# A two-layer attention and mixture-of-experts kernel: key sums of the second attention taken by TensorE, routing places by the eight largest, one register load per block, output rows fetched ahead of weights

### What is the reference?

```python
x = x + jnp.tanh(g_xattn[0]) * _L0_xattn_ref(_layernorm(x), ctx_2048, ...)
x = x + jnp.tanh(g_ffn[0]) * _L0_ffn_ref(_layernorm(x), ...)
x = x + jnp.tanh(g_xattn[1]) * _L1_xattn_ref(_layernorm(x), ctx_2048, ctx_2048)
x = x + jnp.tanh(g_ffn[1]) * _L1_ffn_ref(_layernorm(x), ...)
```

```python
qk = jnp.einsum('bdm,bdn->bmn', qh, kh) * scale      # 8 heads of 32
sm = jax.nn.softmax(qk, axis=-1)
ret = jnp.einsum('bmn,bcn->bcm', sm, vh)
...
scores = jax.nn.sigmoid(x @ gate_w)
topk_w, topk_i = jax.lax.top_k(scores, TOP_K)        # 6 of 32 experts
```

### What does the change do?

Everything computed stays the same; how and when changes in eight places.

1. Attention 1: the exponentials stay unscaled. `attend1` has eight more matmuls per tile, with a block of ones as weights, that give each key sum beside the product; `tile_out1` takes the reciprocal of that 128 x 256 part of PSUM and multiplies. `a1sum`, `inverse_sum1` and POOL's `normalize1` are gone. Every piece of the routing comes one to three steps earlier in the loop, and the units 2 and 3 are finished in it rather than in FFN 1's head; POOL issues the 48 scatters in one row.
2. `choose0` has three adds and one maximum over six pair sums for eight maximum and minimum operations; `place` has MAX8 on masked positions in place of the comparison, product and sum over 8 places (`eq`, `prod`, `posf`, 128 x 512 each).
3. The pieces put into attention 0's loop stand at other steps (projection 7 for 9, scores 13 for 17, choice 17 to 22 for 22 to 26, places 23, 24, 27, 28 for 27, 29), and in FFN 0's head up to three steps earlier.
4. `goes_to` is in three parts, one per block, for the group of four blocks after the current one.
5. PE loads one register per block, after `gate_up` of the block before.
6. SP loads the rows of layer 0 first, and then all weights of layer 1. `y2` has four buffers, the fourth in `xs`.
7. `routed_sum` adds halves in place, and POOL does the first two levels of tiles from 2 on in layer 0 and the first level of odd tiles in layer 1.
8. `choose1` has fewer operations.

```diff
-XS_RING, Y_RING, Y2_RING, IDX = 8, 4, 3, 4
+XS_RING, Y_RING, Y2_RING, IDX = 8, 4, 4, 4
...
-                sp.wait_ge(cf["g_ps"], LAST[0])
-                for first in range(0, 8, 4):
-                    tiles_in(1, first, 4, cw["gu1"])
-                sp.wait_ge(cf["x_sh"], NT)
-                shared_in(1)
                 layer_out(0)
                 for t in range(NT):
                     sums_in(0, t)
-                    if 2 <= t < 6:
-                        tiles_in(1, 4 * t, 4, cw["gu1"])
+                shared_in(1)
+                for first in range(0, TILES[1], 4):
+                    tiles_in(1, first, 4, cw["gu1"])
...
-                def experts_of(layer, b):
-
-                    n = min(IDX, BLOCKS[layer] - b)
-                    _, experts = nc.values_load_multi_w_load_instructions(
-                        tab[0:1, 1, b:b + n], engines=(mybir.EngineType.PE,), min_val=0, max_val=EXPERTS - 1)
-                    return experts
+                def expert_in(q):
+
+                    layer, _, b, _ = units[q]
+                    if b == 0:
+                        pe.wait_ge(cp["tab"], layer + 1)
+                    _, of_block[q] = nc.values_load_multi_w_load_instructions(
+                        tab[0:1, 1, b:b + 1], engines=(mybir.EngineType.PE,), min_val=0, max_val=EXPERTS - 1)
...
                     if q < end:
                         gate_up(q)
+                    if q + 1 < end and routed(q + 1):
+                        expert_in(q + 1)
...
+                    for k in range(2):
+                        for j in range(PER_TILE):
+                            last = pe.matmul(bank(0)[j * HD1:(j + 1) * HD1, D:2 * D], ones[:, 0:HD1],
                                              a1pT[t % 2][:, j, k, :], start=k == 0, stop=k == 1, skip_group_check=True)
...
-                        step(dve.tensor_tensor(prod_, eq_, over_places(pos[:, :, :]), ALU.mult))
-                        step(dve.tensor_reduce(posf[:, :, 0:k], prod_, AX.X, ALU.add))
-                        dve.tensor_copy(posi[:, here, 0:k], posf[:, :, 0:k]).then_inc(cp["placed"], 1)
+                        step(dve.tensor_tensor(pos[:, :, :], pos[:, :, :], mask[:, here, :], ALU.mult))
+                    else:
+                        pick_first(pos, posf, 2)
+                        dve.tensor_scalar(posi[:, here, 0:k], posf[:, :, 0:k], 1.0, None, ALU.subtract).then_inc(cp["placed"], 1)
...
-                    if layer == 0 and t >= 2:
-                        k = k // 2
-                        dve.wait_ge(cf["half"], t - 1)
+                    if pooled(layer, t):
+                        dve.wait_ge(cf["half"], sum(1 for i in range(layer * NT + t + 1) if pooled(i // NT, i % NT)))
                     else:
                         dve.wait_ge(*y2_landed(layer, t))
-                    step(dve.tensor_reduce(acc[:, t % 2, :], y2[:, t % Y2_RING, 0:k * D].rearrange("p (k d) -> p d k", k=k),
-                                           AX.X, ALU.add))
+                        step(dve.tensor_tensor(y[:, 0:n], y[:, 0:n], y[:, n:2 * n], ALU.add))
+                    if layer == 1:
+                        step(dve.tensor_tensor(y[:, D:2 * D], y[:, D:2 * D], y[:, 2 * D:3 * D], ALU.add))
+                    elif not pooled(layer, t):
+                        step(dve.tensor_tensor(y[:, 0:2 * D], y[:, 0:2 * D], y[:, 2 * D:4 * D], ALU.add))
+                    step(dve.tensor_tensor(acc[:, t % 2, :], y[:, 0:D], y[:, D:2 * D], ALU.add))
                     dve.tensor_tensor(x[:, t, :], x[:, t, :], acc[:, t % 2, :], ALU.add).then_inc(cf["sum"], 1)
...
-                def inverse_sum1(n):
-
-                    dve.wait_ge(cx["exp"], n + 1)
-                    if n >= A1_RING:
-                        dve.wait_ge(cx["p"], n - A1_RING + 1)
-                    dve.reciprocal(a1rs[:, n % A1_RING, :], a1sum[:, n % A1_RING, :]).then_inc(cx["rs"], 1)
...
-                    dve.scalar_tensor_tensor(x[:, t, :], bank(0)[:, 0:D], tgate[:, 1:2], x[:, t, :], ALU.mult,
-                                             ALU.add).then_inc(cx["x"], 1)
+                    step(dve.reciprocal(inv1[:, :], bank(0)[:, D:2 * D]))
+                    dve.scalar_tensor_tensor(inv1[:, :], bank(0)[:, 0:D], tgate[:, 1:2], inv1[:, :], ALU.mult,
+                                             ALU.mult).then_inc(cx["out"], 1)
+                    dve.wait_ge(cx["out"], t + 1)
+                    dve.tensor_tensor(x[:, t, :], x[:, t, :], inv1[:, :], ALU.add).then_inc(cx["x"], 1)
```

More of the change, by code:

```diff
@@ L1350, in choose0 @@
[L1350 to L1357 removed]
+                        four = sf.rearrange("p t (g i) -> p (t g) i", g=GROUPS)
@@ L1402, in place @@
                                                mask[:, here, :].rearrange(flat), 0.0, ALU.mult, ALU.add)
-                        step(dve.tensor_tensor(wgt[:, :, :], mask[:, here, :], score[:, :, :], ALU.mult))
-                        dve.tensor_tensor(kq[:, :, :], kx[:, :, :], mask[:, here, :], ALU.mult)
+                        sc = masked[:, :, 0:EXPERTS] if layer else score[:, :, :]
+                        step(dve.tensor_tensor(wgt[:, :, :], mask[:, here, :], sc, ALU.mult))
                         dve.tensor_tensor(xaug[:, here, D:D + EXPERTS], kx[:, :, :],
@@ new lines, in goes_to @@
+                    if part == 0:
+                        step(dve.tensor_tensor(own[:, 0:n, :], expert_no[:, :].unsqueeze(1).to_broadcast([P, n, EXPERTS]),
+                                               block_expert[:, blocks].unsqueeze(2).to_broadcast([P, n, EXPERTS]),
+                                               ALU.is_equal))
+                    elif part == 1:
+                        for i in range(b, b + n):
+                            dve.wait_ge(xs_in[i % XS_RING], 16 * ring_turn(layer, i, XS_RING))
+                        step(dve.tensor_tensor(both[:, 0:n, :, :], xs[:, slots, D:].rearrange("p n (c e) -> p n c e", c=2),
+                                               own[:, 0:n, :].unsqueeze(2).to_broadcast([P, n, 2, EXPERTS]), ALU.mult))
+                    else:
+                        if ring_turn(layer, b, XS_RING) > 1:
+                            dve.wait_ge(cf["y_sb"], done_before(layer, b + n - 1, XS_RING))
+                        step(dve.tensor_reduce(dot[:, slots, :], both[:, 0:n, :, :], AX.X, ALU.add))
+                        step(dve.copy_predicated(idxf[:, blocks], filled[:, blocks], dot[:, slots, 0]))
+                        for i in range(b, b + n):
+                            earlier = ring_turn(layer, i, Y_RING) - 2
+                            if earlier > 0:
+                                dve.wait_ge(y_out[i % Y_RING], 16 * earlier)
+                        dve.tensor_copy(idxi[:, slots], idxf[:, blocks]).then_inc(cf["idx"], n)
```

362 lines of the change are left out of this document (152 added, 210 removed).

### What did one profiled run look like?

One profiled execution on the slowest core, in us unless ns is written; L12 is line 12 of the kernel. 1 busy time (PEld: TensorE's weight loads), 2 busy tenths in 40 slices (PEclk: granted clock), 3 DMA queues, 4 the chain that ended last, 5 costly groups with the idle time before them and its releaser, 6 DMA issues.

```text
span 983.2 us, 19955 instructions
## 1 busy us (share of the span) xinstructions
PE 730.5 (74%) x5595; PEld 540.4 (55%) x5595; DVE 584.4 (59%) x1344; ACT 444.1 (45%) x1057; POOL 500.0 (51%) x579
## 2 busy tenths in 40 slices
PE   5638777677776875999999999435587649998940
PEld 4625445445454663777777777323355537777730
DVE  5997878968878372444444444275665615454538
ACT  4536787566674211444444444224462105555630
POOL 4433676588887632333333333235558754555530
PEclk9867778576585897999999999756776879999985
DMA  8905999799998875666666666682006435555546
GB/s 278 340 1 105 182 171 158 131 218 205 194 185 172 255 245 168 199 193 205 189 203 184 203 186 188 223 345 106 1 2 191 165 121 162 187 161 186 172 159 203
DMA packets 221971, 175.49 MB, mean 178 GB/s; under 512 B 146586, under 2 KB 200810, under 8 KB 220842
## 3 DMA queue, kind: packets, MB, share of 16 engines
q1 hardware_dynamic: 207866, 132.52, 53.3%
q0 software_dynamic: 13728, 41.17, 11.6%
q10 hardware_dynamic: 272, 0.52, 0.1%
HBM read 87.92 MB, written 52.69 MB: 143 GB/s over the span
## 4 chain that ended last, share of the span: by engine, by line
POOL 26%; issue 24%; PE 15%; DVE 11%; DMA 9%; ACT 5%; SPq 0%; POOLq 0%; DVEq 0%; ACTq 0%
POOL y_dram L1690 12%; POOL xs_dram L1680 6%; DMA pT<-p 6%; ACT e L1156 5%; DVE acc L1545 4%; POOL p L1667 4%; PE psum L993 4%; PE psum L1026 3%; DVE nmax L1297 2%; POOL W L1706 2%; PE psum L982 1%; PE psum L956 1%; PE psum L860 1%; POOL W L1698 1%; DMA W<-y_dram 1%
## 5 line engine op out<-in xcount | busy, mean ns | idle before, releaser
L1690 POOL DMA_INDIRECT y_dram<-ybuf,idxi x174 | 166.9, 959 | 232.2 <-ACT ybuf L1205 225.3
L1493 DVE COPY hT<-psum 88x256 f32<-88x256 f32 (+2 forms) x214 | 74.3, 347 | 241.4 <-PE psum L1005 241.2
L993 PE MATMUL psum<-W,xTs 128*128 x696 | 195.6, 404 | 10.9 <-issue 6.5
L1156 ACT ACTIVATE e<-psum,nmax 128x1024 f32<-128x1024 f32 x128 | 142.5, 1113 | 75.8 <-POOL p L1667 44.2
L1297 DVE TENSOR_REDUCE nmax<-psum 128x1 f32<-128x1024 f32 x128 | 153.0, 1220 | 35.9 <-PE psum L860 23.6
L1667 POOL TENSOR_SCALAR p<-e 128x1024 f16<-128x1024 f32 x128 | 134.5, 1051 | 74.8 <-ACT e L1156 50.3
L860 PE MATMUL psum<-kstack,qstack 128*128 128x512 bf16 x256 | 108.9, 521 | 46.7 <-ACT e L1156 43.0
L1680 POOL DMA_INDIRECT xs_dram<-xaug,posi x112 | 110.1, 983 | 49.2 <-issue 33.2
L993 PEld LDWEIGHTS psum<-W,xTs 128*128 128x128 f32 x696 | 115.0, 191 | 36.0 <-issue 16.0
L1195 ACT ACTIVATE sg<-psum 128x176 f32<-128x176 f32 (+2 forms) x214 | 60.9, 285 | 149.1 <-PE psum L993 83.5
L1205 ACT ACTIVATE ybuf<-psum,dot 128x256 f32<-128x256 f32 x174 | 82.4, 474 | 101.0 <-PE psum L1026 100.6
(11 more groups left out here) (238 smaller groups left out, 1221.5 us busy)
## 6 DMA issues: line engine op xcount, KB each, us to landing
xs<-xs_dram SPq DMA_DIRECT2D x174, 160.0 KB, 3.2
W<-in_wffn SPq DMA_DIRECT2D x17, 1024.0 KB, 6.9
xs_dram<-zeros SPq DMA_DIRECT2D x2, 5120.0 KB, 25.5
oT<-in_wffn SPq DMA_DIRECT2D x96, 88.0 KB
osb_v<-in_wffn SPq DMA_DIRECT2D x94, 88.0 KB
W<-y_dram SPq DMA_DIRECT2D x8, 1024.0 KB, 6.5
W<-y_dram SPq DMA_DIRECT2D x8, 768.0 KB, 4.5
W<-in_wffn SPq DMA_DIRECT2D x4, 768.0 KB
```

The lines of the kernel that those rows point to most:

```text
L993: last = pe.matmul(out, xTs[:, n % 2, k, :], Wv[layer][:, k, :, :, bass.DynSlice(of_block[q], 1), :], start=k == 0, stop=k == KD - 1)
L1156: act.activation(e[:, s % 2, :], bank(s_bank(s), 2), ACT.Exp, bias=nmax[:, s % S_RING:s % S_RING + 1], accum_out=esum[:, t, head:head + 1] ...
L1690: pool.indirect_dma_start(y_dram[layer][:, :], bass.IndirectOffsetOnAxis(idxi[:, slot:slot + 1], 0), ybuf[:, b % Y_RING, :], None).then_in ...
```

### How long did it take before?

| | |
|---|---|
| median of 3 runs | 984.89 us (984.3 to 984.92) |
| the profiled execution's own time | 984.9 us |
| its span in the trace | 983.2 us |
| PE, DVE, ACT, POOL busy | 74%, 59%, 45%, 51% of the span |
| attention 0 and what is ahead of it | to about 325 us |
| FFN 0, head and routed blocks | to 628 us |
| sums of layer 0 and attention 1 | to about 750 us, its scatters to 803 us |
| FFN 1, routed blocks | 812 to 949 us |
| last sums and store | to 983 us |
| load of a block's rows, issue to landing | 3.2 us (median of 174) |

### Faster or slower?

The kernel now needs 3.7% less time.

The changed kernel takes 947.81 us in the median of 4 runs (946.74 to 950.9), the kernel before 984.9 on the same chip: a ratio of 0.963, 95% interval 0.9606 to 0.9653. It is 37 us faster where 52 were forecast, so the time is 15 us above the number. It lies inside the 915 to 954 us outside of which the prediction left 0.2, above the 925 to 940 to which it gave 0.45, and near the totals of the rivals (a) and (c), 949 and 945. The profiled execution took 946.74 us, its span is 945.0.

The account below looks back on a forecast made before the run. No engine was taken to bound the whole; each stage was read for the wait that ends last. Terms -8 - 5 + 2.5 - 6 - 22 - 2.5 - 6 - 5 = -52 from 984.9 gave 932.9 us, range 925 to 940 (chance 0.45).

Parts of the forecast that it names:

- (a): Rival: attention 1 stays bound by PE at half clock, or by DVE and POOL excluding each other; total 949, chance 0.17.
- (c): Rival: attention 0 gives nothing as POOL sets its pace, and SP's rows hold FFN 0 in several groups; 945, chance 0.12.
- Attention 0: Term: shorter choice and place operations in smaller portions take back 8 of ACT's 29.4 us waiting for DVE; -8 us.
- FFN 0's head: Term: pieces at earlier steps end the last place near 351, so POOL's scatters start sooner; -5 us.
- Blocks of FFN 0: Term: DVE stalls about 4.8 us once for block 7's rows, half covered by two blocks in flight; +2.5 us.
- Between the layers: Term: rows loaded ahead of weights speed the scatter's landing (-3.5), sums in halves -1.3 per tile; -6 us.
- Attention 1: Term: without POOL's scaling, DVE bounds at 4.0 us per step and the first scatter comes earlier; -22 us.
- Scatters of layer 1: Term: 48 scatters with 2 norms of 1.5 us take 64 us instead of 66.2; -2.5 us.
- FFN 1: Term: one register load per block gives 1.57 us per block against 1.665, and `goes_to` is split; -6 us.
- Last sums: Term: halves on DVE with POOL helping odd tiles; -4 if all in series, 9 to 10 earlier side by side; -5 us.
- The end of the program: Stretch from the start of the very last addition to the end of the span; no change forecast, 0 us.

Follow-up runs that it names:

- e8: Changed kernel with the pieces in attention 0's loop put back at their old steps, new operations kept: 951.73 us, ratio 0.9667.
- e1: Changed kernel with `goes_to` in one piece at the group's own first block again, in FFN 0 alone: 941.26 us, ratio 0.9528.
- e4: Changed kernel with POOL's share of layer 1's last sums given back to DVE: 942.02 us, ratio 0.9571.
- e6: Kernel before, with SP's order alone changed (rows of layer 0 first, then all weights of layer 1): 983.87 us, ratio 0.9977.
- e7: Changed kernel with POOL's half sums of layer 0 given to DVE: 951.51 us, ratio 0.9648.
- e5: Changed kernel with the last two parts of `place` ahead of `tile_out1` in DVE's step of attention 1: 942.63 us, ratio 0.9574.
- e10: Changed kernel with `goes_to` in one piece in both FFNs, last sums by DVE alone, `place` before `tile_out1`, POOL's norms of units 2 and 3 later: 930.43 us.
- e2: Changed kernel with PE's registers loaded four blocks at a time ahead of `gate_up` of every fourth block again: 955.5 us, ratio 0.9672.
- e11: Kernel before, with only one register per block loaded behind `gate_up` of the block before, in both FFNs: 973.44 us, ratio 0.988.
- e3: Changed kernel with `goes_to` in one piece at the group's own first block again, in FFN 1 alone: 945.24 us, ratio 0.959.

### Why was the prediction right in direction and 15 us too low?

- **Attention 0, -8.** One profile shows -7.2, the mean of ten profiles of this code -4.7. How it divides between steps and operations stays open (e8). The term is too large by that mean: ACT's wait for the row maximum fell by 13 us between the two profiles, but its wait for POOL's quantisation stayed (44.2 us before, 45.4 after).
- **FFN 0's head, -5.** POOL resumes 3.0 us sooner relative to the last exponential, and 1.3 were lost between the scatters and `gate_up`. The norm of unit 3 began 20.3 us after the last exponential instead of 18.1 (327.49 and 334.50). From this norm to the scatter it took 16.5 us instead of 21.7: -5.2, so the term is right for the places that were moved, and the late norm took 2 back. Over all profiles less of that stands: the norm came 18.7 to 20.3 us after the last exponential with the new steps and 18.1 to 18.4 with the old code. The 1.3 us are within the spread of equal code (31.1 to 35.0 from the scatter to `gate_up`). Why the norm comes later was not tried.
- **Blocks of FFN 0, +2.5.** The mechanism was right, at the block named, and so was the step that "two blocks of 2.49 us in flight cover half": of the 5.53 us PE stood 2.95. It cost 4.3 (e1: 3.9), because PE's clock fell behind the wait, a cost that the term left out. Where the clock stayed up, in e4, the stretch was 2.5 longer than before, the figure on record.
- **Between the layers, -6.** Measured -5.9, of which e6 shows -3.5 for the order of SP alone, the figure on record.
- **Attention 1, -22.** Measured -19.1. DVE was on the path (e7) and the reciprocal took 1.75 us. The first half of rival (a), PE bound at half clock, did not come about: the clock was 0.75. Its other half did in part: POOL and DVE exclude each other in the half sums and cost DVE 5 us. The prediction names this and puts nothing of it into the 4.0 us per step. PE's wait for `place` is the other thing that the sum lacks; e5 takes most of it away.
- **Scatters of layer 1, -2.5.** Measured +3.5. This is the largest miss, 6 us. "48 of 972 + 320 ns with 2 norms of 1.5 us" takes POOL to be busy throughout; POOL stood 4.88 and 1.94 us before the norms of the units 2 and 3, that is, it had caught up with DVE. The term counts how long the norms take, and not when the statistics that they read are there. Moving them behind more scatters did not help (e10), as a scatter then waits; having the places earlier did (e5).
- **FFN 1, -6.** Measured -8.5. The sequencer's round of 1.57 us was right (1.51 to 1.59 measured), the split of the old loss was not: all of it was the batch of registers (e2, e11), and the parts of `goes_to` gave nothing, if they did not cost about 1 us (e3). The Trainium skill, "DMA: Bandwidth & Descriptors", section "Latency and other measured facts", gives a floor of about 600 ns for a `tensor_load`, which the compiler spreads by unrolling four times. This case's trace does not agree: the instruction took 332 ns at 824.2 us before the change and 302 in the median after it, and loading four at once is the slower form in FFN 1.
- **Last sums, -5.** Measured -4.1 for the sums, which is the price worked out for all in series. From tile 0's last addition to tile 7's, e4 without POOL is 2.0 us shorter. The Trainium skill, "SBUF — State Buffer", section "Who interferes with whom", says that a DVE instruction with two inputs in SBUF contends with a GpSimd instruction that reads SBUF, and that the shared port pair is an exclusive lock. The trace agrees: the addition of 1.91 us, 0.42 in e4, ended 0.29 us after POOL's. **The end of the program, 0:** measured +2.7. No step of the prediction had it: POOL's DRAIN used to begin at 947.4 and be long over at the store, and work that is given to POOL late makes it the last event.

Put together, measured less forecast: -1.9 for the start, +0.8 attention 0, +3.3 the head, +1.8 blocks of FFN 0, +0.1 between the layers, +2.9 attention 1, +6.0 scatters, -2.5 FFN 1, +0.9 last sums, +2.7 the end: 14 us of the 15. These are differences of one profile from another, and by the other profiles attention 0 gave less than here. None of the rivals happened whole: that the time lies beside the totals of (a) and (c) is chance, as neither's cause brought it there. Most of the miss stands in two queues of POOL, the scatters with their norms and the end of the program.

### What carries over to other kernels?

When a reordering lets one engine run a queue in a row, list every instruction of that queue with the moment at which its input is ready: here the norms, not the scatters, stood in the way. A wait that is moved earlier by a few steps to hide work is paid by whatever stands behind it in the same queue; check it for the first groups, where the ring is not yet ahead, and allow for PE's clock: here 2.95 us in which PE stood cost 4.3. And work given to an idle engine near the end of a program must be weighed against what that engine does last, and against the port that it shares.

### What did the runs show of the hardware?

- GpSimd's DRAIN at the end of the program lasts 8.38 us when it follows an addition and 8.66 to 8.76 us when it follows indirect DMAs, counted from about the start of the last instructions; in e4 and in the kernel before it is hidden, in the changed kernel it adds 2.7 us.
- A register load in PE's queue costs 0.13 us per block where PE's own round is 1.41 us, four at once 0.9 us; in FFN 0, with 2.49 us per block, neither costs anything (e11).
- A wait of PE in FFN 0 cost more than its length: PE stood 2.95 us in the changed kernel, the matmuls behind it ran slow (1.92 us instead of 1.03), and the blocks took 4.3 us longer. After 2.13 us in e4 the clock stayed up and they took 2.5 longer.
- Equal code in attention 0 took 222.7 to 227.2 us in ten profiles, while eight routed blocks of FFN 0 have a median of 19.92 or 19.93 us in every profile.
